# Attention and expert layer on eight cores: a second PSUM bank, reordered splits and a moved product in step 12

### What does this kernel compute?

```python
q, k, v = x @ Wq.T, x @ Wk.T, x @ Wv.T          # 32 query heads, 8 key/value heads of 128
q = q * cos + rotate_half(q) * sin              # the same for k
scores = einsum(q, k) / sqrt(128)
scores = where(abs(i - j) < 128, -inf, scores)  # near keys are masked out
out = softmax(scores) @ v @ Wo.T
x = layernorm(x + out)
x = layernorm(x + x @ W_base.T + b_base + experts(x))   # sparsemax router, low-rank experts
```

### What was edited?

The second half of the last projection (the last unit of `rope_order`) is written to ps_t instead of ps_r, and waits for v's last split instead of the products of the half before it. The first transpose of step 13 waits for all products with cos and sin instead of v's last split. In step 12 GpSimd splits one set of weights, writes the masks and then makes the low parts of p; the other two splits come at the step's end, after the rotation and low part of q's second half, which stood at the start of step 13. ScalarE's two casts and its copy of q's second half move in the same way. Wo's product for step 12 moves, on TensorE, from behind the second transpose of step 13 to behind p times v of its fourth tile, and VectorE's addition with it. At the start of the kernel v's third projection unit stands ahead of the fourth unit of `rope_order`, `project(3)`.

```diff
@@ -289,7 +289,7 @@
             return (ps_m[:], ps_o[:], free_bank[0], free_bank[2], ps_t[:], ps_r[:])[r]
 
         def rope_bank(r):
-            return startup_bank(r) if r < 6 else ps_r[:]
+            return startup_bank(r) if r < 6 else ps_t[:] if r == len(rope_order) - 1 else ps_r[:]
 
         def value_bank(u):
             return (free_bank[1], free_bank[3], ps_m[:], ps_o[:], ps_m[:])[u] if u < 5 else ps_t[:]
@@ -584,17 +584,25 @@
 
             def even_step(s):
                 todo = list(step_splits[s])
-                split(*todo[0])
-                split(*todo[1])
+                last = s == MOVED_STEPS[-1]
+                split(*todo.pop(0))
+                if last:
+                    masks_by_key(s + 2)
+                else:
+                    split(*todo.pop(0))
                 moved_low(s, POOL_LOWS[0])
                 moved_low(s, POOL_LOWS[1])
                 rotated(step_rope(s, 0))
-                split(*todo[2])
+                if not last:
+                    split(*todo.pop(0))
                 moved_low(s, POOL_LOWS[2])
                 moved_low(s, POOL_LOWS[3])
                 qk_low(step_rope(s, 0))
-                if s == MOVED_STEPS[-1]:
-                    masks_by_key(s + 2)
+                if last:
+                    rotated(step_rope(s, 1))
+                    qk_low(step_rope(s, 1))
+                    for w in todo:
+                        split(*w)
 
             def odd_step(s):
                 todo = list(step_splits[s])
@@ -616,9 +624,6 @@
                 qk_low(step_rope(s, 1))
 
             def light_step(s):
-                if has_moved(s - 1):
-                    rotated(step_rope(s - 1, 1))
-                    qk_low(step_rope(s - 1, 1))
                 if s + 1 < STEPS:
                     for h in range(H):
                         norm(s + 1, h)
@@ -656,7 +661,10 @@
 
                 what, n, half = rope_order[r]
                 bank = rope_bank(r)
-                if r >= len(start_rope):
+                if r == len(rope_order) - 1:
+
+                    pe.wait_ge(v_split, 4 * PAIRS)
+                elif r >= len(start_rope):
 
                     pe.wait_ge(rope_sin, r)
                 if what == "k":
@@ -743,7 +751,7 @@
                     pe.wait_ge(rope_sin, 5)
                 elif is_light(s) and t == 0:
 
-                    pe.wait_ge(v_split, 4 * PAIRS)
+                    pe.wait_ge(rope_sin, len(rope_order))
                     pe.wait_ge(pT_split, max(k - 1, TV))
                 elif is_light(s):
 
@@ -912,9 +920,9 @@
             project_v(1)
             project(1)
             project(2)
-            project(3)
             pe.wait_ge(rope_sin, 1)
             project_v(2)
+            project(3)
             scores(0, 0)
             scores(0, 1)
             project(4)
@@ -1016,9 +1024,7 @@
                     scores(s + 1, 0)
                     scores(s + 1, 1)
                 turn_p(s, 1)
-                if has_moved(s - 1):
-                    times_wo(s - 1)
-                elif more:
+                if more and not has_moved(s - 1):
                     scores(s + 1, 0)
                     scores(s + 1, 1)
                 times_v(s, 0)
@@ -1034,7 +1040,7 @@
                 times_v(s, 2)
                 turn_p(s, 4)
                 times_v(s, 3)
-                if more and not has_moved(s - 1):
+                if more:
                     times_wo(s - 1)
                 turn_p(s, 5)
                 if not more:
@@ -1256,15 +1262,14 @@
                 split_high(*todo.pop(0))
                 norm(s + 1, 0)
                 exp(s + 1, 2)
-                if last:
-                    split_high(*todo.pop(0))
                 moved_high(s, 0)
                 moved_high(s, 1)
                 moved_high(s, 2)
                 exp(s + 1, 3)
                 moved_high(s, 3)
                 moved_high(s, 4)
-                split_high(*todo.pop(0))
+                if not last:
+                    split_high(*todo.pop(0))
                 norm(s + 1, 1)
                 moved_high(s, 5)
                 norm(s + 1, 2)
@@ -1274,6 +1279,10 @@
                     v_high(value)
                 qk_high(step_rope(s, 0))
                 o_high(s)
+                if last:
+                    split_high(*todo.pop(0))
+                    qk_high(step_rope(s, 1))
+                    split_high(*todo.pop(0))
 
             def odd_step(s):
                 todo = list(step_splits[s])
@@ -1304,9 +1313,7 @@
             def light_step(s):
                 more = s + 1 < STEPS
                 todo = [w for w in step_splits[s] if w in high_on_act]
-                if has_moved(s - 1):
-                    qk_high(step_rope(s - 1, 1))
-                else:
+                if not has_moved(s - 1):
                     o_high(s - 1)
                 p_high(s, 0)
                 p_high(s, 1)
@@ -1680,8 +1687,6 @@
                     mask_max(s + 1, 1)
                 if more:
                     invert(s + 1, 0)
-                if has_moved(s - 1):
-                    add_y(s - 1)
                 p_low(s, 2)
                 if more:
                     invert(s + 1, 1)
```

### Where does the old version spend its time?

How to read it: one execution, slowest core, us unless ns; L and a number is a source line. 1 busy time by engine, 2 the same in 40 slices (tenths; PEclk the granted TensorE clock), 3 DMA queues, 4 the chain that set the end, 5 groups by cost and what they waited for, 6 DMA issues and landing times.

```text
span 401.1 us, 6128 instructions; the slowest of 8 cores (396.3 to 401.1 us)
## 1 busy us (share of the span) xinstructions
PE 381.6 (95%) x2111; PEld 324.7 (81%) x2111; DVE 315.7 (79%) x570; ACT 266.4 (66%) x424; POOL 276.5 (69%) x241
## 2 busy tenths in 40 slices
PE   8989999997999999999999999999999979999995
PEld 3877898765888888888978888888888778886895
DVE  2598997849898969796979979897879784876644
ACT  4525568745968687966968596757888494676321
POOL 2180667736888989867889787767977799377700
PEclk9999999999999999999999999999999989999998
DMA  6941312754647473727374754627372842030001
GB/s 186 301 169 53 81 52 92 182 149 103 185 119 198 113 191 113 187 73 165 107 200 116 186 156 132 184 68 180 101 178 106 207 109 64 15 108 0 2 0 54
DMA packets 19167, 49.96 MB, mean 125 GB/s; under 512 B 4416, under 2 KB 4928, under 8 KB 19136
## 3 DMA queue, kind: packets, MB, share of 16 engines
q1 hardware_dynamic: 19136, 49.57, 45.5%
HBM read 27.01 MB, written 0.52 MB: 69 GB/s over the span
## 4 chain that ended last, share of the span: by engine, by line
PE 47%; SPq 15%; DVE 12%; DMA 8%; POOL 8%; issue 5%; ACT 5%; ACTq 0%; DVEq 0%
SPq L419 14%; PE ps_s L651 5%; PE ps_s L653 4%; PE ps_s L652 4%; DMA p<-p 4%; DVE p L1456 4%; POOL p_lo L515 3%; PE ps_r L651 3%; PE ps_r L653 3%; PE ps_r L652 3%; DMA sin_sb<-in_sinT 3%; ACT pM_hi L1128 2%; PE ps_t L756 2%; PE ps_m L812 2%; PE ps_m L813 2%
## 5 line engine op out<-in xcount | busy, mean ns | idle before, releaser
L515 POOL TENSOR_TENSOR p_lo<-p,pM_hi 128x512 fp32r<-128x512 f32 x48 | 66.6, 1406 | 23.4 <-ACT pM_hi L1128 23.4
L1105 ACT ACTIVATE p<-p,neg_max 128x896 f32<-128x896 f32 x64 | 66.8, 1044 | 18.1 <-DVE neg_max L1441 16.8
L1128 ACT CAST pM_hi<-p 128x512 fp32r<-128x512 f32 x84 | 47.5, 613 | 15.8 <-DMA p<-p 15.8
L1438 DVE CUSTOM_DVE_ANT_0 p<-ps_s,mask 128x896 f32<-128x896 f32 x48 | 52.1, 1085 | 6.1 <-PE ps_s L653 5.7
L1456 DVE STREAM_TRANSPOSE p<-p 128x896 f32<-128x896 f32 x48 | 51.8, 1093 | 3.3 <-ACT p L1111 3.1
L1111 ACT ACTIVATE p<-p,row_inv 128x896 f32<-128x896 f32 x52 | 52.6, 1037 | 1.7 <-DVE row_inv L1446 1.7
L651 PE MATMUL ps_s<-k_hi,q_hi 128*128 128x448 f32 (+2 forms) x128 | 48.9, 382 | 2.4 <-POOL q_lo L504 1.5
L491 POOL TENSOR_TENSOR rope_a<-rope_a,rope_s 128x512 f32<-128x512 f32 x27 | 36.7, 1360 | 15.4 <-DVE rope_s L1392 15.4
L653 PE MATMUL ps_s<-k_hi,q_lo 128*128 128x448 f32 (+2 forms) x128 | 47.2, 369 | 0.0
L652 PE MATMUL ps_s<-k_lo,q_hi 128*128 128x448 f32 (+2 forms) x128 | 47.2, 369 | 0.0
L1460 DVE TENSOR_TENSOR p_lo<-p,pM_hi 128x512 fp32r<-128x512 f32 x36 | 43.0, 1197 | 4.6 <-ACT pM_hi L1128 4.6
(11 more groups left out here) (300 smaller groups left out, 1134.8 us busy)
## 6 DMA issues: line engine op xcount, KB each, us to landing
p<-p SPq DMA_DIRECT2D x192, 112.0 KB, 2.3
stage<-in_wq SPq DMA_DIRECT2D x18, 512.0 KB, 3.6
stage<-in_wo SPq DMA_DIRECT2D x16, 512.0 KB, 3.7
stage<-in_wk SPq DMA_DIRECT2D x8, 256.0 KB, 3.0
stage<-in_wv SPq DMA_DIRECT2D x4, 512.0 KB, 3.9
p<-in_xT SPq DMA_DIRECT2D x4, 256.0 KB, 5.7
p<-in_xT SPq DMA_DIRECT2D x2, 512.0 KB, 8.9
stage<-in_wv SPq DMA_DIRECT2D x2, 256.0 KB, 7.0
```

Source lines behind the costliest of these rows:

```text
L515: nc.gpsimd.tensor_tensor(raw_tile(s, t, p_lo), raw_tile(s, t), high_tile(t).bitcast(F32), ALU.subtract).then_inc(pM_split, 1)
L1105: nc.scalar.activation(row(s, h), row(s, h), ACT.Exp, bias=neg_max[:, s % 2, h:h + 1], scale=SCALE, accum_out=row_sum[:, s % 2, h:h + 1]). ...
L1128: nc.scalar.copy(high_tile(t), raw_tile(s, t)).then_inc(pM_hi_done, 1)
L1438: nc.vector.tensor_tensor_reduce(row(s, h), *tiles, 1.0, MASKED, ALU.add, ALU.max, row_max[:, j, h:h + 1]).then_inc(masked, 1)
```

### What were the times without the change?

| | us |
|---|---|
| median of 3 runs | 402.07 (401.26 to 402.59) |
| the profiled execution, its own time | 402.85 |
| its span, on the slowest core (core 4) | 401.1 |
| span of the eight cores | 396.3 to 401.1 |
| TensorE busy | 381.6 (95%) |
| VectorE busy | 315.7 (79%) |
| GpSimd busy | 276.5 (69%) |
| ScalarE busy | 266.4 (66%) |
| step 12 on core 4: first half of q's last projection, 24 matmuls at full clock | 321.66 to 324.54 |
| GpSimd's weight splits ahead of p's low parts | 324.10 to 326.57 |
| GpSimd's first two low parts of p | 326.57 to 329.50 |

### What was predicted before the run?

The prediction took TensorE, busy 95% of the span, to set the pace. Step 13 starting 2.5 us earlier, with nothing counted for the start, gave 402.07 - 2.5 = 399.6 us, range 397.6 to 402.0.

### Faster or slower?

Change in run time: -0.46%.

The changed kernel takes 0.9954 of the time before, with a 95% interval of 0.9933 to 0.9975: 1.85 us less at 402 us. The medians of 13 runs each are 400.97 us (before: 402.59 us). In some runs the cores of one die or of both worked at a lower granted clock and took some per cent longer, so the ratios compare runs without this, and for the last experiment, in which cores 0 to 3 had it in every run (granted clock about 0.93), only cores 4 to 7 are read.

A forecast was written before the change was run, and what follows sets the result against it.

The forecast's parts named there:

- the bank gives TensorE 3.8 us at the projection's end: Step 12, second half of q's last projection: ends 3.8 us earlier, 2.2 from idle time and 1.6 from the clock.
- step 13 can't start before VectorE has read the second half out of ps_t: Step 13's first transpose writes ps_t and must wait for VectorE's second pair of products, which ends at 333.81 us.
- step 13 starts 2.5 us earlier and all of it reaches the end: Start of step 13: 2.5 us earlier, not 3.8, with the whole 2.5 us taken off the kernel's time.
- The sum: Whole kernel: 402.07 - 2.5 = 399.6 us, with nothing counted for the start.
- the limit that the prediction named: Step 13's first transpose: its wait for VectorE's products from ps_t holds the gain to 2.5 us, not 3.8.
- The danger for the other side: Step 13's first copy, behind ScalarE's casts: TensorE dry about 2 us, clock falls twice, about 403.5 us; slower had chance 0.09.
- Wo's product only fills another place: Wo's product, moved on TensorE: it keeps its matmuls and only fills another place; no time counted.
- the reordered start is worth nothing: Kernel start: v's projection fills a 1.70 us wait, but the scores still wait for q's low part; nothing counted.

The follow-up runs named there:

- the last experiment: The whole change with the two transpose banks of steps 13 to 15 exchanged; cores 4 to 7 span 396.5 us, against 398.4 for the kernel before.

### Why was the prediction right?

**The main cause of the measured outcome** (0.9954 of the time before, 1.85 us less): in step 12 TensorE no longer stands 2.2 us until VectorE has read the projection's bank, because the second half has a bank of its own, and GpSimd no longer splits two sets of weights ahead of p's low parts (one stood before the first two, the other before the last two). Both together cut 2.0 us from step 12's first scores to the end. With the new bank alone the kernel took 1.0022 of the time before (0.9998 to 1.0045), because TensorE then stood 2.89 us for a low part; with the reordering alone it took 1.0005 (0.9974 to 1.0036), because the 2.2 us were still there. The gain is of the pair, and neither part has a share of its own that the times show.

**That the bank gives TensorE 3.8 us at the projection's end** (2.2 idle, 1.6 of a lower clock) was right for the core that was read: 17.4 us from the scores to p times v became 13.4 on cores whose clock had fallen after the wait. On the four others it was 15.9 before, so there the gain was 2.5 us. In the mean it was 3.2. The 1.6 us of clock are no fixed cost: with the same wait in place and only the work reordered, one core of eight fell and not four.

**That step 13 can't start before VectorE has read the second half out of ps_t** was right, and it set the size. That read ended 19.8 us after step 12's scores before, and 19.1 to 20.2 us after; the transpose starts 0.1 us later. This is why 3.2 us of earlier p times v became 2.2 us at the transpose, after idle time of 0.4 to 1.3 us. When the transpose was given the other bank, which VectorE had long read, this idle time was gone and the transpose came 1.0 us earlier.

**That step 13 starts 2.5 us earlier and all of it reaches the end** was the term that was too large: it measured 2.2 us at the transpose, 2.0 at the end in the traces and 1.85 in the times. There were two reasons. The sum was taken on the slowest core, one of those with a fallen clock (22.3 us from scores to transpose), while the others took 21.95 before. That this did little harm is in part luck: the cores at full clock then lost 1.1 us to late low parts, so that all eight came to the transpose within 0.4 us of each other. And behind the transpose about 0.3 us were given back (64.96 us from there to the end became 65.21). The rows show one wait there that is new: the third tile of scores in step 13 starts 0.4 us late on all eight cores, for VectorE. The prediction had no term for it. That it makes up the 0.3 us was not tried by itself.

**What stands behind the limit that the prediction named.** It looked for VectorE's read alone. With that wait taken away the transpose came 1.0 us earlier and the end not at all (85.07 us after step 12's scores, against 85.10). On one of the four cores read, TensorE then stood 0.85 us for ScalarE's copy of the transposed tile, which stands behind two weight casts and q's cast. On the other three it stood 0.3 us for GpSimd's low part of q and came to p times v within 0.15 us of that copy. So VectorE's read, GpSimd's low part and ScalarE's list are limits of nearly the same length; beside VectorE's read the prediction named only ScalarE's list, and that as a danger.

**The danger for the other side**, that TensorE runs dry for 2 us behind ScalarE's list and the clock falls, did not come about. In the kernel as changed ScalarE's copy of the first transposed tile is done before TensorE is through with the second transpose, and no core waits more than 0.1 us for it.

**That Wo's product only fills another place** was right for the kernel as changed, but it is more than filler: put back to its old place, with the rest kept, it takes the kernel to 1.0033 of before (1.0003 to 1.0063). TensorE stands 2.4 to 2.6 us for the low part of Wo, which GpSimd now makes late.

**That the reordered start is worth nothing** was right: with the old start and the rest kept the ratio was 0.9943 (0.9920 to 0.9966), and the first transpose of step 0 came at 46.4 us, against 46.1 with the new start and 46.1 before. The scores wait for q's low part, which VectorE has ready at 31.1 us before and 30.9 us after, in the mean of cores that lie between 29.4 and 32.9 us.

### What carries over to other kernels?

A second buffer pays only if what comes next is ready: here, alone, it moved a wait of 2.2 us by seven microseconds and turned it into one of 2.9 us, until the work that feeds the next stage was pulled forward too. When work is put off to make room, look up who reads its result and move that reader as well. And before removing the last visible wait, follow the next engine's list to the same point: here three limits lay within about a microsecond of each other, and taking away the last one gave nothing.

### What did the runs show of the hardware?

**The same idle time does not always cost the clock.** Before the change, each of the eight cores stood 2.2 us in step 12. Four went on at full clock and four fell to the lower level for a part of the next 5 us. Windows of the 5 us behind the wait, on core 0 (full) and on core 4 (fallen), kernel before:

```profile
323.66:328.66 5.00, 5.00 (x33) 4.61 (x34) 5.00 (x6) 5.00 (x10) 5.00 (x4) 1.00 0.32 105
```

```profile
326.92:331.92 5.00, 5.00 (x27) 4.90 (x28) 5.00 (x6) 5.00 (x8) 5.00 (x4) 0.66 0.33 105
```

It made the projection 1.5 us longer on the fallen cores (p times v started 17.3 instead of 15.9 us after the scores), but the transpose came only 0.35 us later, since the cores at full clock then lost 1.1 us to late low parts. All eight had the full clock (1.00) right ahead of the wait, and with the same wait left in place and the work around it reordered one core of eight fell (0.69). Why one core falls and another does not is open. The Trainium skill, TensorE: Matmul & The Clock Gate, in "Part 1: The HAM clock gate", says that the activity monitor's window runs freely, so that the same kernel has another number of slow matmuls from run to run. Eight cores that differ after the same wait fit it; no run here shows the window itself.

**VectorE and GpSimd hold each other up in the subtractions from SBUF.** After the change, core 3 starts its first low part on VectorE just ahead of GpSimd's addition, and the two following ones beside GpSimd's subtractions:

```profile
321.20 0.68 DVE L1467 TENSOR_TENSOR p_lo<-p,pM_hi 128x512 fp32r<-128x512 f32 x1
...
321.88 3.40 DVE L1467 TENSOR_TENSOR p_lo<-p,pM_hi 128x512 fp32r<-128x512 f32 x2
```

```profile
321.27 1.76 POOL L491 TENSOR_TENSOR rope_a<-rope_a,rope_s 128x512 f32<-128x512 f32 x1
322.99 3.43 POOL L515 TENSOR_TENSOR p_lo<-p,pM_hi 128x512 fp32r<-128x512 f32 x2
```

The same subtraction takes 0.68 us in one place and 1.70 in the other, and GpSimd's addition 1.76 us where it takes 1.29 elsewhere. On core 0, in the rows shown further up, GpSimd's addition starts first and keeps its 1.29 us, and VectorE's subtraction takes 1.28 us: the addition ends at 323.96, and 0.55 us later the subtraction is done. The last of the two that follow is done 0.56 us behind the end of GpSimd's last low part (327.36 and 327.92). So in these rows the one that starts first keeps its time, and the other finishes only after it. On cores 0, 2, 5 and 7 of the kernel after, 138 such subtractions start on VectorE while a GpSimd operation of this kind runs, and 134 of them end between 0.51 and 0.59 us behind its end. VectorE's reads from PSUM keep their 0.68 us. The Trainium skill, SBUF — State Buffer, "Who interferes with whom", says that a VectorE instruction with two SBUF inputs contends with a GpSimd instruction that reads SBUF; these rows agree. Three such subtractions lie in the part of VectorE's list that sets the start of step 13. What it would be worth to move them apart was not tried.
